# Attention row sums: VectorE sums one PSUM bank in sixteen, ScalarE takes five slots of three banks

## What was changed

In every block past `PLAIN[w]`, TensorE writes one of the 16 banks of scores into bank 3 (VBANK), right behind the first slot's three, and VectorE sums its exponentials as a polynomial of degree 4 in three passes: a copy out of PSUM with the sum of y, then y(y + PA), then that plus PE4 times y, with its sum. The other 15 banks are five slots of 3 for ScalarE, in banks 0 to 2 and 4 to 6. VectorE does the passes of a block before it takes the first result in bank 7 that TensorE finished after it, and TensorE writes bank 3 again once the first pass over it is done. The bound becomes one on the norms of q and k (squares by VectorE, summed by TensorE next to the diagonal) in place of the one by their largest elements. Where the bound does not hold, ScalarE takes bank 3 too. Space is found by two buffers for XN2 in place of four and by loading B1C late.

```diff
+VBANK = 3
+def slots(w, r):
+    return SLOTS[r % 2] if r < PLAIN[w] else (3,) * SPB
...
 # TensorE, score blocks
-                    for size in SLOTS[r % 2]:
+                    for slot, size in enumerate(slots(w, r)):
                         if n >= 2:
                             e.wait_ge(aE, n - 1)
+                        if size == 4 and nX > 0:
+                            e.wait_ge(vX, nX)
...
                         mm.then_inc(pSCR, 1)
                         n += 1
+                        if slot == 0 and r >= PLAIN[w]:
+                            if nX > 0:
+                                e.wait_ge(vX, nX)
+                            hp = (ga % 2) * 64
+                            kb = KB if gb % 2 == ga % 2 else KS
+                            e.matmul(PS[:, VBANK, :],
+                                     kb[w % 2][hp:hp + 64, gb // 2, t0 * P:(t0 + 1) * P],
+                                     QB[w % 2][hp:hp + 64, ga // 2, :],
+                                     start=True, stop=True, tile_position=(hp, 0)).then_inc(pX, 1)
+                            ga += 1
+                            nX += 1
                         spare = min(spare + SPARE[size], SPARE[size] + 1.0)
...
 # TensorE, diag(w, c)
+                for i in range(8):
+                    mm = e.matmul(PS[:, b, 8 + 2 * i:10 + 2 * i],
+                                  SQ[:, i // 4, i % 4 * P:(i % 4 + 1) * P], GM2B[:],
+                                  start=True, stop=True)
...
 # VectorE
+            def power_sums():
+                nonlocal nX, nS
+                w, r = blocks[nX]
+                nX += 1
+                e.wait_ge(vS, nS)
+                e.wait_ge(pX, nX)
+                e.tensor_scalar(YV[:], PS[:, VBANK, :], 1.0, 0.0, ALU.mult, ALU.add,
+                                accum_out=ZY[:, w % 2, r:r + 1]).then_inc(vX, 1)
+                e.wait_ge(vX, nX)
+                step(e.scalar_tensor_tensor(YV[:], YV[:], PA, YV[:], ALU.add, ALU.mult))
+                e.scalar_tensor_tensor(YV[:], YV[:], PE4, YV[:], ALU.add, ALU.mult,
+                                       accum_out=ZT[:, w % 2, r:r + 1]).then_inc(vS, 1)
+                nS += 1
+            def power_sums_to(count):
+                while nX < count:
+                    power_sums()
             def bank():
                 nonlocal kM
+                power_sums_to(VBEFORE[kM])
                 kM += 1
                 e.wait_ge(pM, kM)
...
-                e.reduce_max(QMX[:, w % 2, mc:mc + 1], QB[w % 2][:, mc, :], axis=AX,
-                             apply_absolute_value=True)
...
-                e.reduce_max(KMX[:, w % 2, 0, c:c + 1], KB[w % 2][:, c, :], axis=AX,
-                             apply_absolute_value=True)
-                e.wait_ge(vM, kM - 1)
-                e.reduce_max(KMX[:, w % 2, 1, c:c + 1], KS[w % 2][:, c, :], axis=AX,
-                             apply_absolute_value=True)
+                e.reduce_max(NRM[:, c, :], PS[:, b, 8:24].rearrange("p (s x) -> p s x", s=2),
+                             axis=AX).then_inc(vM, 1)
+            def squares(w, c):
+                e.tensor_tensor(SQ[:, 0, :], QB[w % 2][:, c, :], QB[w % 2][:, c, :], ALU.mult)
+                e.tensor_tensor(SQ[:, 1, :], KB[w % 2][:, c, :], KB[w % 2][:, c, :],
+                                ALU.mult).then_inc(vPR, 1)
...
 # VectorE, tail(w, t): the row sums
+                power_sums_to(v_blocks(w, NG * (t + 1)))
...
                 step(e.reduce_sum(ZS[:], ZC[:, w % 2, NG * t:NG * (t + 1), :], axis=AX))
+                if lo < NG:
+                    step(e.scalar_tensor_tensor(ZS[:, lo:], ZP[:, lo:], C4, ZS[:, lo:],
+                                                ALU.mult, ALU.add))
```

More of the change, by code:

```diff
@@ L68, with v_blocks @@
 )
-LIMIT = 60.0
+RANGE = 0.2
+C4 = 1.0 / 24.0
+C3 = 1.0 / 6.0 + RANGE ** 2 / 96.0
+C2 = 0.5
+C1 = 1.0 - RANGE ** 4 / 384.0
+PA = C3 / (2.0 * C4)
+PE4 = C2 / C4 - PA * PA
+PG = C1 - C4 * PA * PE4
+LIMIT2 = RANGE ** 2 / 1.03
 PLAIN = (18, 2, 2, 2)
+VBANK = 3
 ALL_BANKS = (7, 6, 5, 4, 3, 2, 1, 0)
 ONE_BANK = (7,)
+def slots(w, r):
+    return SLOTS[r % 2] if r < PLAIN[w] else (3,) * SPB
+def v_blocks(w, r):
+    return sum(64 - p for p in PLAIN[:w]) + max(0, r - PLAIN[w])
 def build_nc():
@@ L118, in build_nc @@
         XN = S("XN", [P, 2, 1024], BF16)
-        XN2 = S("XN2", [P, 4, 1024], BF16)
+        XN2 = S("XN2", [P, 2, 1024], BF16)
         XLT = S("XLT", [P, DC, WT], BF16)
@@ L123, in build_nc @@
         EO = [S("EA", [P, 2048], BF16), S("EB", [P, 1536], BF16)]
+        SQ = S("SQ", [P, 2, WT], BF16)
+        YV = S("YV", [P, 512], F32)
         PROD = S("PROD", [P, 2, WT], F32)
@@ L126, in build_nc @@
         BO = S("BO", [P, 1024], F32)
-        ZC = S("ZC", [P, 2, 64, SPB], F32)
+        ZC = S("ZC", [P, 2, 64, SPB + 1], F32)
+        ZY = S("ZY", [P, 2, 64], F32); ZT = S("ZT", [P, 2, 64], F32)
+        ZP = S("ZP", [P, NG], F32)
         ZS = S("ZS", [P, NG], F32)
@@ L132, in build_nc @@
         NUM = S("NUM", [P, 2, 4, NG], F32)
-        QMX = S("QMX", [P, 2, DC], F32); KMX = S("KMX", [P, 2, 2, DC], F32)
-        QM1 = S("QM1", [P, 1], F32); KM1 = S("KM1", [P, 1], F32)
-        FLAT = S("FLAT", [P, NR], I32)
+        NRM = S("NRM", [P, DC, 2], F32)
+        NR1 = S("NR1", [P, 2], F32); NR2 = S("NR2", [P, 2], F32)
+        FLAT = S("FLAT", [P, NR], I32); SEL = S("SEL", [P, NR], I32)
         BN6 = S("BN6", [P, 2, 6], F32); BNT = S("BNT", [P, 2, 6], F32)
@@ L150, in build_nc @@
         SWAP = S("SWAP", [P, P], BF16)
-        GM2 = S("GM2", [P, 2], F32); GMB = S("GMB", [NG, DC, P], BF16)
+        GM2 = S("GM2", [P, 2], F32); GM2B = S("GM2B", [P, 2], BF16); GMB = S("GMB", [NG, DC, P], BF16)
         TRI = S("TRI", [P, P], BF16); ONEB = S("ONEB", [P, P], BF16)
@@ L156, in build_nc @@
         BQS = S("BQS", [P, 8], F32); BKS = S("BKS", [P, 8], F32); BV = S("BV", [P, 8], F32)
-        B1C = S("B1C", [P, 256], F32)
+        B1C = PROD[:, 0, 0:256]
         IOT16 = S("IOT16", [P, 16], I32)
@@ L183, in build_nc @@
         YT = [VB[:].rearrange("p c t -> p (c t)").bitcast(F32),
-              XN2[:].rearrange("p a d -> p (a d)").bitcast(F32)]
+              XLT[:].rearrange("p c t -> p (c t)").bitcast(F32)]
         YC = [XRF[:, 3072 + i * 512:3584 + i * 512] for i in range(2)]
@@ L203, in build_nc @@
         pM = sem("pM"); vM = sem("vM")
-        vQK = sem("vQK")
+        vQK = sem("vQK"); pX = sem("pX"); vX = sem("vX"); sB1 = sem("sB1")
         pSCR = sem("pSCR"); aE = sem("aE"); vPR = sem("vPR")
@@ L214, in build_nc @@
             (BV, bvc), (IDF, c_identf), (GMB, c_gmb), (TRI, c_tri), (ONEB, c_onesb), (ONEF, c_onesf),
-            (WRT, wrt), (BRB, brb), (B1C, b1c), (BO, bob),
+            (WRT, wrt), (BRB, brb), (BO, bob),
             (IOT16, c_iota16), (CNT, c_cnt0), (DESC, c_desc), (CN0, c_cnt0),
@@ L221, in build_nc @@
         MARK = {}
+        VBEFORE = []
         def wait_piece(e, u):
@@ L245, in _ @@
         def _(e):
-            ring, base, kM = ALL_BANKS, 0, 0
+            ring, base, kM, nX = ALL_BANKS, 0, 0, 0
             def bank():
@@ L254, in bank, with ends @@
                 return ring[(kM - 1 - base) % len(ring)]
+            def ends():
+                VBEFORE.append(nX)
             def new_ring(banks):
@@ L279, in xlt @@
                 mm.then_inc(pM, 1)
+                ends()
                 MARK["xlt", w, tc] = kM
@@ L310, in diag @@
                 for t0 in range(4):
-                    mm = e.matmul(PS[:, b, 2 * t0:2 * t0 + 2],
-                                  PROD[:, c % 2, t0 * P:(t0 + 1) * P], GM2[:],
+                    e.matmul(PS[:, b, 2 * t0:2 * t0 + 2],
+                             PROD[:, c % 2, t0 * P:(t0 + 1) * P], GM2[:],
+                             start=True, stop=True)
+                yield 2
+                for i in range(8):
+                    mm = e.matmul(PS[:, b, 8 + 2 * i:10 + 2 * i],
+                                  SQ[:, i // 4, i % 4 * P:(i % 4 + 1) * P], GM2B[:],
                                   start=True, stop=True)
                 mm.then_inc(pM, 1)
+                ends()
                 MARK["d", w, c] = kM
@@ L322, in bound @@
                 e.wait_ge(vQK, w + 1)
-                e.matmul(PS[0:1, b, 0:1], QM1[:], KM1[:], start=True, stop=True).then_inc(pM, 1)
+                if w == 0:
+                    e.wait_ge(sINB, N_INB)
+                e.matmul(PS[:, b, 0:2 * P], ONEF[:], PROD[:, 0, 0:2 * P],
+                         start=True, stop=True).then_inc(pM, 1)
+                ends()
                 MARK["b", w] = kM
@@ L582, in exps @@
                 t0, gb = divmod(r, NG)
-                for i, size in enumerate(SLOTS[r % 2]):
+                for i, size in enumerate(slots(w, r)):
                     n = SPH * w + SPB * r + i
                     b0 = (n % 2) * 4
+                    if less and i == 3 and r >= PLAIN[w]:
+                        e.wait_ge(vX, v_blocks(w, r) + 1)
```

(81 more changed lines are left out.)

## The computation

```python
Q = X_embed @ W_q + b_q; K = X_embed @ W_k + b_k; V = X_embed @ W_v + b_v
Q = (Q * scale).reshape(n, heads, l, d)      # scale = 1/32, d = 64
K = (K * scale).reshape(n, heads, l, d)
scores = jnp.einsum('neax,nebx->neab', Q, K)
A = jax.nn.softmax(scores, axis=2)
diag = jnp.diagonal(A, axis1=2, axis2=3)
out = (diag[..., None] * V.reshape(n, heads, l, d)).reshape(n, l, hid) @ W_o + b_o
...
x = x + attention(layernorm(x));  x = x + experts(layernorm(x))
```

## Where the time went without the edit

| | before |
|---|---|
| time, median of 3 runs (us) | 2639.79 (2637.83 to 2643.04) |
| profiled execution: time / span of its slowest core (us) | 2636.67 / 2634.9 |
| spans of the 8 cores (us) | 2628.0 to 2634.9 |
| ScalarE busy (us, share of span) | 2042.1, 78% |
| TensorE matmul busy | 2112.7, 80% |
| VectorE busy | 552.4, 21% |

### Its profile

The page is one execution under the profiler, slowest core; times in us unless marked ns, Lnnn a source line. Parts: engine busy times, 40 slices in busy tenths (PEclk is TensorE's granted clock), DMA queues, the critical chain, the costliest instruction groups (busy, mean ns, idle before and its releaser), DMA issues. The chain is left out here.

```text
span 2634.9 us, 24767 instructions; the slowest of 8 cores (2628.0 to 2634.9 us)
## 1 busy us (share of the span) xinstructions
PE 2112.7 (80%) x9896; PEld 708.9 (27%) x9904; DVE 552.4 (21%) x1265; ACT 2042.1 (78%) x2709; POOL 149.3 (6%) x202
## 2 busy tenths in 40 slices
PE   5878787877777878778787877777777599999997
PEld 2212111211111212111111221111111256666664
DVE  5322122222121212121112221110110211222221
ACT  2999999999999999999999999999999311111110
POOL 0000000000000000000010000000000101111101
PEclk9787676768676766776676768655555699999999
DMA  9999999999999999999940000040000279999985
GB/s 197 130 112 119 117 121 125 123 121 119 118 122 123 120 121 121 119 122 116 122 58 12 9 12 9 13 140 0 13 8 4 66 263 285 301 313 291 295 283 140
DMA packets 38846, 329.47 MB, mean 125 GB/s; under 512 B 8721, under 2 KB 9553, under 8 KB 26432
## 3 DMA queue, kind: packets, MB, share of 16 engines
q0 software_dynamic: 16000, 156.41, 50.2%
q1 hardware_dynamic: 22000, 171.30, 19.8%
q10 hardware_dynamic: 720, 0.08, 0.0%
HBM read 449.05 MB, written 157.63 MB: 230 GB/s over the span
## 5 line engine op out<-in xcount | busy, mean ns | idle before, releaser
L461 PE MATMUL PS<-AR 64*128 64x512 bf16 x4096 | 1094.0, 519 | 446.0 <-ACT EA L593 235.8
L593 ACT ACTIVATE EA<-PS 128x1536 bf16<-128x1536 f32 x580 | 978.5, 1687 | 13.6 <-PE PS L461 12.6
L593 ACT ACTIVATE EB<-PS 128x1536 bf16<-128x1536 f32 x580 | 878.3, 1514 | 21.0 <-PE PS L461 20.6
L461 PEld LDWEIGHTS PS<-AR 64*128 64x128 bf16 x4096 | 156.0, 101 | 1151.8 <-ACT EA L593 511.7
L641 ACT ACTIVATE AR<-PS,B1C 128x320 bf16<-128x320 f32 x128 | 67.6, 528 | 455.4 <-PE PS L546 454.2
L290 PE MATMUL PS<-XLT,WR 128*128 128x512 bf16 x768 | 291.9, 468 | 2.5 <-DVE XLT L703 0.9
L523 PE MATMUL PS<-WR,AR 128*128 128x512 bf16 (+1 forms) x1248 | 231.6, 380 | 4.7 <-issue 4.7
L546 PE MATMUL PS<-AR,WR 128*128 128x0 bf16 x1600 | 177.8, 274 | 0.5 <-DVE AR L887 0.5
L546 PEld LDWEIGHTS PS<-AR,WR 128*128 128x128 bf16 x1600 | 156.8, 98 | 21.3 <-issue 2.1
L593 ACT ACTIVATION_READ_ACCUMULATOR EA<-PS 128x1 f32 x580 | 158.1, 273 | 0.0
L593 ACT ACTIVATION_READ_ACCUMULATOR EB<-PS 128x1 f32 x580 | 157.2, 271 | 0.0
(11 more groups left out here) (116 smaller groups left out, 1091.6 us busy)
## 6 DMA issues: line engine op xcount, KB each, us to landing
w1b<-w1t POOLq DMA_DIRECT2D x64, 1024.0 KB, 19.5
w2b<-w2t POOLq DMA_DIRECT2D x64, 1024.0 KB
WR<-w2b SPq DMA_DIRECT2D x26, 2048.0 KB, 13.0
WR<-w1b SPq DMA_DIRECT2D x25, 2048.0 KB, 13.8
XA<-w1b SPq DMA_DIRECT2D x7, 2048.0 KB, 11.6
XA<-w2b SPq DMA_DIRECT2D x6, 2048.0 KB, 15.1
XA<-x SPq DMA_DIRECT2D x16, 512.0 KB, 53.7
XR<-x SPq DMA_DIRECT2D x16, 512.0 KB, 59.0
```

The source lines that it names most:

```text
L461: mm = e.matmul(PS[:, (n % 2) * 4 + i, :], kb[w % 2][hp:hp + 64, gb // 2, t0 * P:(t0 + 1) * P], QB[w % 2][hp:hp + 64, ga // 2, :], start=T ...
L593: e.activation(EO[n % 2][:, 0:size * 512], scores, AF.Exp, accum_out=ZC[:, w % 2, r, i:i + 1]).then_inc(aE, 1)
```

## Forecast, written ahead of the run

The prediction took ScalarE to bound the attention blocks: 2640 us, less 99 us saved there, plus 30 us for order, the longer first slot, norms, tail and start, gave 2571 us, with a range from 2540 to 2618 us.

## Measured

The edit cost 0.54% of the run time.

The change made the kernel a little slower: 2653.51 us median (2648.58 to 2689.2, 6 runs) against 2637.56 us (2632.62 to 2643.04, 6 runs) for the kernel before, a ratio of 1.0054 with a 95% interval from 1.0036 to 1.0071. It was forecast at 2571 us. The profiled execution took 2648.58 us, and the span of its slowest core (core 2) is 2646.8 us.

A forecast was written before the change was run, and what follows sets the result against it.

The forecast's parts named there:

- ScalarE is the bound: Attention blocks: ScalarE busy 295 of 300 us; 3 banks instead of 4 save 426 ns in 232 blocks, 99 us at most.
- TensorE is late for ScalarE: Attention blocks before the change: ScalarE waits for TensorE only some 20 us, while TensorE waits 304 of 1400 us for ScalarE.
- Each pass takes about 0.7 us: VectorE's three passes over bank 3 take about 0.7 us each, 2.2 us a block.
- VectorE would be near half busy: VectorE, busy 59 of 300 us before, would be near half busy with the passes, at no cost by itself.
- What costs is order: Passes ahead of emptying bank 7: some 30 to 60 cases of about 0.4 us on ScalarE, within 30 us taken off.
- TensorE's room: TensorE's slot with 1.5 filling matmuls takes 1.38 us, under ScalarE's 1.42 to 1.5; the first slot takes 1.64.
- The small rest: Longer first slot, small norm matmuls, longer tail and the start: together with the bank 7 cases, 30 us.
- The squares of q and k: On VectorE, the squares that come and the maximum passes that go are about even.
- The other side: Passes hold bank 7 or 3 in most blocks: 0.5 us idle each, 116 us against 99, about 2657 us; slower 0.08.

## Review

### Why the prediction was wrong

The main cause of the measured outcome: VectorE's second and third pass over a block's bank stand, in its own order of work, ahead of the emptying of bank 7, the one bank through which TensorE's other work goes. TensorE runs its filling and the scores in one order, so it stood before bank 7, and the next scores came late for ScalarE. With those two passes left out the kernel took 2584.1 us against 2653.5; with the two passes kept and only moved behind the emptying it took 2622.6. Of the 69 us, 31 are thus shown to be order. Of the other 38, some 25 lie in the stretches where the next window's keys are projected; there the move did not bring the emptying forward, and whether order or the amount of VectorE's work costs them is open.

The prediction's steps:

- *ScalarE is the bound, and a slot of 3 banks in place of 4 saves 426 ns in 232 blocks, 99 us, all on the path.* Right in its cause: ScalarE was busy 2042.1 us and is busy 1955.6, and the experts simply started when the attention ended: what follows the last exponential took 571.7 us before and 566.5 after. With neither passes nor norm work the kernel took 2572.1 us, 65 us under before (2637.6).
- *TensorE is late for ScalarE by some 20 us between 300 and 1700 us.* It was 27: the two groups that this was read from leave out a third with 7 us. This changes little.
- *Each pass takes about 0.7 us.* Right: 691 and 692 ns.
- *VectorE would be near half busy, which costs nothing by itself.* It was busy 134 of 300 us. Outside the stretches where the next window's keys are projected, the runs bear the step out: ScalarE lost 94 us there with all passes kept and two of them behind the emptying, and 84 with no passes.
- *What costs is order, 30 to 60 cases of about 0.4 us on ScalarE, and with TensorE's room, the norms, the tail and the start 30 us in all.* This is the step that failed. It names the right mechanism and was mis-sized: ScalarE's waits for scores rose from 36.2 to 139.2 us (93 to 174 times), so by 103 us and not 30. The cases would be 12 to 24 us of the 30, and all three passes cost 74 us (2653.5 against 2579.1 without them). Their number was about right: without the passes ScalarE waited 128 times, 67.9 us in all, so they brought 46 more waits and 71 us. That makes some 1.5 us for each more wait, and not 0.4. No row of the kernel before shows such a case, and the 0.4 us has no working.

  What makes a case so dear: a wait for bank 7 is followed by the whole next item of the filling, which is due before the next scores. After a wait of 1.92 us in front of the diagonal its matmuls took 1.05 us at TensorE's upper clock level, and ScalarE was idle for 1.39 us; after another wait of 1.92 us they took 1.87 us at the lower level, and ScalarE was idle for 2.58 us.

  Where the cases are: the short fillings of the key steps (one matmul that swaps the keys, then the diagonal) come just when passes are due: TensorE's wait before the diagonal came to 23.9 us in 17 times. Counted as ScalarE's time beyond undisturbed slots (1.425 us for 3 banks, 1.855 for 4), the last quarter of each of the first three windows, where the keys are projected, lost 21 to 24 us, against 6 before.
- *The small rest: the longer first slot, the norms, the tail and the start.* The copy out of bank 3 costs 5 us (2584.1 against 2579.1 us with no pass), within the spread of the runs. The norm work costs 7 us without the passes (2579.1 against 2572.1) and some 17 beside them. With neither, 31 us are left over the 2640 - 99 = 2541 us that the full saving would give; TensorE's room in the shorter block is the likely cause, not shown by a run of its own. These add up to 5 + 7 + 31 = 43 us, more than the 30 by themselves. With the 69 us of the two passes this makes 112 against the 99 saved.
- *The squares of q and k cost VectorE about what the maximum passes did.* They cost less: the maximum passes took about 0.68 us each, three for each of a window's eight groups of 128 columns, and the squares take 0.42 us each, two for each group.
- *The other side: the passes hold bank 7 or bank 3 in most blocks, 0.5 us of new idle time per block, 2657 us.* The time is near, and so is 103 / 232 = 0.44 us per block. But the waits are not in most blocks: ScalarE's rose by 81 and TensorE's for VectorE by 42 (31 to 73) in 232 blocks, and each was dearer. That the product comes out near 2657 is in part luck. Bank 3 had no part in it, as TensorE never waited for its first pass in the change as made. That wait appears only when all three passes are moved behind: then TensorE waits 90.6 us for the first pass over bank 3 and the kernel takes 2681.3 us. A chance of 0.08 for slower was too small for a price per case that no row had shown.

The Trainium skill, page "PSUM — Partial Sum Buffer", section "Engine vs sequencer instructions", states that VectorE's queue is strictly first in, first out. The trace agrees: the copy of the swapped keys began at 1517.01, right as the third pass ended, with its input ready since 1514.75. So an idle share of VectorE (it was busy 134 of 300 us) doesn't help a result that stands behind other work.

### What to carry to other kernels

Work that is handed to a half idle engine is priced by the longest chain that it puts ahead of something another engine waits for, and not by busy time: look first for what there is only one buffer of, here bank 7. To price one such wait, add the work that the waiting engine still has to do before it serves the bottleneck, at the clock at which it will run. Split the handed work: what frees a shared buffer (the copy, 5 us) may stand early, what only needs doing some time (the two passes) belongs behind the emptying. Here moving the copy too cost more than it gave (2681.3 us, against 2622.6 with the copy left in its place). And check each short step for a result that comes ready within the moved work: at the swap of the keys the move won nothing.

### What the runs showed of the hardware that was not expected

TensorE's clock fell around such a wait. In the kernel after, TensorE was idle from 1515.83 to 1517.75 us, before the diagonal, for bank 7. Windows of TensorE around it (length, busy time, granted clock, DMA share, GB/s):

```profile
1510.00:1514.00 4.00, 3.16 (x16) 1.00 0.00 0
1514.00:1517.70 3.70, 1.35 (x8) 0.88 0.00 0
1517.70:1522.00 4.30, 4.11 (x22) 0.50 0.00 0
```

It ran at its upper level (2.4 GHz) from 1510 to 1514 us, was busy 1.35 of the 3.70 us around the wait, and stood at its lower level (1.2 GHz) right behind it: three score matmuls took 0.60 us before and 1.03 us after. After a wait of the same 1.92 us that ended at 429.94 us the diagonal's matmuls still ran in 1.05 us, and the lower level came at about 431.5 us. So where the fall lands sets the price of a wait: ScalarE was idle for 1.39 us in that case and 2.58 us in the other. That the wait brings the fall about is not shown, as the clock of the kernel before stood at 0.50 from 1860 to 1950 us, a stretch with no wait for bank 7. Over the whole run the mean granted clock of the slowest core was 0.743 against 0.756; what that costs by itself was not measured.
